# Graph attention on one core: larger of two exponentials for 1024 columns, three units turned by DMA, GpSimd normalises

### What is the reference?

```python
def _L0_gnn_ref(hidden, adj, W, b):
    hw = hidden[None, :, :] * W[:, None, :]
    e = jnp.einsum('knd,md->knm', hw, hidden) + b[:, None, None]
    e = jax.nn.leaky_relu(e, negative_slope=LEAKY_SLOPE)        # 0.2
    alpha = jnp.where(adj == 1, e[0], NEG_INF)
    ...
    alpha = jax.nn.softmax(alpha, axis=-1)
    return alpha @ hidden
x = _layernorm(x + _L0_gnn_ref(x, adj, L0_gnn_W, L0_gnn_b), axis=-1)
```

### What was edited?

- Three units of a tile are turned by the DMA instead of two, from one buffer `turn` instead of two in alternation; the third turned unit is mixed one slot later.
- For the first 1024 columns of a tile, leaky relu followed by exp is computed as the larger of exp(s + shift) and exp(5 s + steep): ScalarE takes both exponentials (one of 1024 columns into `flat`, two of 512 into PSUM), VectorE takes the maximum in PSUM. The relu and GpSimd's addition for this quarter go away, and so does VectorE's half of the addition for the last quarter, which GpSimd now does at full width.
- The last subtraction and multiplication of the layer norm move from VectorE to GpSimd; VectorE negates the mean for it. The tail stands two slots later.
- The first two adjacency tiles are loaded in quarters, those of the first between those of x.

```diff
-TURNED = 2
+TURNED = 3
+PEAKED = 2
-        turn = sb("turn", [P, 2, 2 * TURNED * BANK], f16)
+        turn = sb("turn", [P, 2 * TURNED * BANK], f16)
+        flat = sb("flat", [P, PEAKED * BANK], f32)
+        def turn_free(eng, i):
+            if not first(i):
+                eng.wait_ge(turned_in[(i - 1) % 2], 16 * ((i - 1) // 2 + 1))
-        LAST_LEAKY_LAG = 11
         T_LAG = 13
+        PEAK_EXP_LAG = EXP_LAG + 1
+        LARGER_LAG = PEAK_EXP_LAG + 1
...
             for c in range(QUARTERS):
                 sp.dma_start(x[:, n * c:n * c + n, :], ...).then_inc(x_loaded[c], 16)
-                if c == 1:
-                    sp.dma_start(adj[:, 0, 0:N // 2], ...).then_inc(adj_begun[0], 16)
-            ...
+                if c:
+                    begin_adj(0, c - 1)
+            begin_adj(0, QUARTERS - 1)
+            for c in range(QUARTERS):
+                begin_adj(1, c)
-            STORE_LAG = 6
+            STORE_LAG = 5
...
-                sp.dma_start_transpose(turned[:, s, :, :], turn[:, s, :]).then_inc(turned_in[s], 16)
+                sp.dma_start_transpose(turned[:, s, :, :], turn[:, :]).then_inc(turned_in[s], 16)
...
+            def normalise(i, s):
+                pool.wait_ge(rstd_ready, i + 1)
+                if not first(i, 2):
+                    pool.wait_ge(stored[s], 8 * (i - s))
+                settled(pool)
+                nc.gpsimd.tensor_scalar(normed[:, s, :], y[:, s, :], neg_mean[:, s:s + 1], rstd[:, s:s + 1],
+                                        ALU.add, ALU.mult).then_inc(norm_ready, 1)
...
-                        if exists(i) and not first(i, HEAD):
+                        if exists(i) and not first(i, HEAD) and c > 0:
                             leaky(i, s, c)
...
+            def exp_flat(i, s):
+                act.wait_ge(shift_ready, i + 1)
+                if not first(i, HEAD + 1):
+                    act.wait_ge(larger_ready, PEAKED * (i - HEAD))
+                nc.scalar.activation(flat[:, :], probs[:, s, 0:PEAKED * BANK], ACT.Exp, bias=shift[:, s:s + 1],
+                                     scale=1.0 / SCORE_SCALE).then_inc(flat_ready, 1)
...
+            def exp_unit(i, s, g):
+                wait_bank(act, i, g)
+                part = probs[:, s, g * BANK:g * BANK + BANK]
+                if g < PEAKED and not first(i, HEAD):
+                    act.wait_ge(steep_ready, i - HEAD + 1)
+                    bias, scale = steep[:, s:s + 1], (1.0 + KINK) / SCORE_SCALE
+                else:
+                    wait_leaky(i, g * BANK // HALF)
+                    bias, scale = shift[:, s:s + 1], 1.0 / SCORE_SCALE
+                nc.scalar.activation(trans_ps[:, bank(i, g), :], part, ACT.Exp, bias=bias,
+                                     scale=scale).then_inc(turn_exp_ready, 1)
...
                 if g < TURNED:
-                    act.wait_ge(turn_exp_ready, TURNED * i + g + 1)
-                    if not first(i, 2):
-                        act.wait_ge(turned_in[s], 8 * (i - s))
-                    out = turn[:, s, g * BANK:g * BANK + BANK]
+                    if g < PEAKED and not first(i, HEAD):
+                        act.wait_ge(larger_ready, PEAKED * (i - HEAD) + g + 1)
+                    else:
+                        act.wait_ge(turn_exp_ready, TURNED * i + g + 1)
+                    turn_free(act, i)
+                    out = turn[:, g * BANK:g * BANK + BANK]
...
-            def do_last_leaky(j, r):
-                ...
-                nc.vector.tensor_tensor(part, part, relu[:, 1, BANK:HALF], ALU.add).then_inc(last_leaky_ready, 1)
+            def do_larger(j, r, g):
+                i = due(j, r, LARGER_LAG + g)
+                if i is None or first(i, HEAD):
+                    return
+                dve.wait_ge(flat_ready, i - HEAD + 1)
+                dve.wait_ge(turn_exp_ready, TURNED * i + g + 1)
+                out = trans_ps[:, bank(i, g), :]
+                nc.vector.tensor_tensor(out, out, flat[:, g * BANK:g * BANK + BANK], ALU.max).then_inc(larger_ready, 1)
...
-                off, u = back_0(j, r, MIX_LAG + (8, 8, 8, 10, 10, 11)[step])
+                off, u = back_0(j, r, MIX_LAG + (10, 10, 10, 12, 12, 13)[step])
...
-            def do_norm(j, r):
-                ...
```

More of the change, by code:

```diff
@@ L102, in graph_attention @@
         shift = sb("shift", [P, 2], f32)
+        steep = sb("steep", [P, 2], f32)
+        neg_mean = sb("neg_mean", [P, 2], f32)
         part_sum = sb("part_sum", [P, 1], f32)
@@ L145, in graph_attention @@
         xwT_split = sem("xwT_split")
-        adj_begun = [sem(f"adj_begun{s}") for s in range(2)]
+        adj_begun = [[sem(f"adj_begun{s}{c}") for c in range(QUARTERS - 1)] for s in range(2)]
         bias_ready = sem("bias_ready")
@@ L155, in graph_attention @@
         leaky_ready = sem("leaky_ready")
-        last_leaky_ready = sem("last_leaky_ready")
         max_part_ready = sem("max_part_ready")
@@ L161, in graph_attention @@
         turn_exp_ready = sem("turn_exp_ready")
+        steep_ready = sem("steep_ready")
+        flat_ready = sem("flat_ready")
+        larger_ready = sem("larger_ready")
         turned_in = [sem(f"turned_in{s}") for s in range(2)]
@@ L207, in back @@
             return (r - lag) // UNITS, (r - lag) % UNITS
[L209 to L216, removed]
         def back_0(j, r, lag):
@@ L247, in wait_probT, with due @@
                 eng.wait_ge(mixed, UNITS * (k // UNITS_T) + t + (2 if t == UNITS_T - 1 else 1))
+        def due(j, r, lag, lag_0=None):
+            t = 2 * UNITS * j + r
+            if lag_0 is not None and t == lag_0:
+                return 0
+            i, u = divmod(t - lag, UNITS)
+            return i if u == 0 and 0 <= i < TILES and (lag_0 is None or i > 0) else None
+        def turn_free(eng, i):
+            if not first(i):
+                eng.wait_ge(turned_in[(i - 1) % 2], 16 * ((i - 1) // 2 + 1))
         def is_last(tile):
@@ L299, in graph_attention @@
         MIX_LAG = T_LAG + 2
-        NORM_LAG = MIX_LAG + 22
         X_RANGE_AT = (5, 9, 13)
@@ L312, in _, with begin_adj @@
             n = TILES // QUARTERS
+            def begin_adj(s, c):
+                cols = slice(HALF * c, HALF * c + HALF)
+                sp.dma_start(adj[:, s, cols], adj_rows[s, :, 0, cols])\
+                    .then_inc(adj_begun[s][c] if c < QUARTERS - 1 else adj_loaded[s], 16)
             for c in range(QUARTERS):
                 sp.dma_start(x[:, n * c:n * c + n, :], x_rows[:, n // 2 * c:n // 2 * c + n // 2, :, :]).then_inc(x_loaded[c], 16)
-                if c == 1:
[L316 to L319, removed]
-            STORE_LAG = 6
+                if c:
[4 more added lines that the diff above has]
+            STORE_LAG = 5
             TURN_LAG = 3
@@ L331, in pair @@
                     if exists(k):
-                        store(k, j - 3, s)
+                        store(k, j - 3 + s, 1 - s)
                     if exists(i - TURN_LAG):
@@ L378, in make_mask @@
                 cols = slice(HALF * c, HALF * c + HALF)
-                if first(i, 2) and c < 2:
-                    pool.wait_ge(adj_begun[s], 16)
+                if first(i, 2) and c < QUARTERS - 1:
+                    pool.wait_ge(adj_begun[s][c], 16)
                 elif c == 0 or first(i, 2):
@@ L389, in leaky @@
             def leaky(i, s, c):
[L390 to L393, removed]
+                part = probs[:, s, HALF * c:HALF * c + HALF]
+                pool.wait_ge(relu_ready, QUARTERS * HEAD + (QUARTERS - 1) * (i - HEAD) + c)
+                nc.gpsimd.tensor_tensor(part, part, relu[:, c % 2, :], ALU.add).then_inc(leaky_ready, 1)
             def deviation(i, s):
-                pool.wait_ge(eps_added, i + 1)
+                pool.wait_ge(eps_added, 2 * i + 2)
                 nc.gpsimd.tensor_tensor(rstd[:, s:s + 1], var_eps[:, s:s + 1], minus_half[:, :],
                                         ALU.pow).then_inc(rstd_ready, 1)
+            def normalise(i, s):
[5 more added lines that the diff above has]
+                                        ALU.add, ALU.mult).then_inc(norm_ready, 1)
             for c in range(QUARTERS):
@@ L412, in pair @@
                             make_mask(i + 1, 1 - s, c)
+                        if c == 1 and exists(i - 3):
+                            normalise(i - 3, 1 - s)
             for j in range(3):
@@ L422, in _ @@
             deviation(TILES - 1, 1)
+            normalise(TILES - 1, 1)
             pool.wait_ge(flag_ready, 1)
@@ L519, in transposes @@
             def transposes(j, r):
-                off, g = back_t(j, r, T_LAG)
+                off, g = back_0(j, r, T_LAG)
                 i = 2 * j + off
@@ L532, in mix @@
             def mix(j, r):
-                off, g = back_t(j, r, MIX_LAG)
+                off, g = back_0(j, r, MIX_LAG)
                 i = 2 * j + off
@@ L538, in mix @@
                     mix_unit(i, g)
-                    n = g - (UNITS - 3 if is_last(i) else UNITS - 2)
```

(82 more changed lines are left out.)

### What does the profiler show before the change?

How to read it: one execution, slowest core, us unless ns; L and a number is a source line. 1 busy time by engine, 2 the same in 40 slices (tenths; PEclk the granted TensorE clock), 3 DMA queues, 4 the chain that set the end, 5 groups by cost and what they waited for, 6 DMA issues and landing times.

```text
span 460.6 us, 11321 instructions
## 1 busy us (share of the span) xinstructions
PE 438.3 (95%) x3648; PEld 329.7 (72%) x3649; DVE 438.9 (95%) x891; ACT 416.9 (91%) x559; POOL 416.7 (90%) x294
## 2 busy tenths in 40 slices
PE   7769899999999999999999999999999999999884
PEld 6327677777777777777777777777777777777673
DVE  3989999999999999999999999999999999999983
ACT  4889799999999999999999999999999999999981
POOL 1549999999999999999999999999999999999820
PEclk9999999999999999999999999999999999999998
DMA  7983677576767865666777665667975676782220
GB/s 228 362 323 68 208 230 228 194 184 169 190 211 234 236 215 197 174 173 202 214 235 236 200 198 174 171 203 229 236 231 195 184 173 186 207 236 51 53 54 21
DMA packets 80951, 88.80 MB, mean 193 GB/s; under 512 B 68352, under 2 KB 76544, under 8 KB 76544
## 3 DMA queue, kind: packets, MB, share of 16 engines
q1 hardware_dynamic: 80224, 88.09, 63.3%
q10 hardware_dynamic: 672, 0.00, 0.1%
HBM read 69.21 MB, written 2.10 MB: 155 GB/s over the span
## 4 chain that ended last, share of the span: by engine, by line
PE 84%; DVE 5%; issue 5%; DMA 2%; ACT 2%; SPq 0%; POOL 0%; POOLq 0%; DVEq 0%; ACTq 0%
PE work_ps L545 22%; PE work_ps L528 16%; PE score_ps L482 11%; PE work_ps L547 11%; PE score_ps L491 11%; PE score_ps L483 11%; DMA x<-in_x 2%; DVE probs L917 1%; DVE probT_lo L866 1%; DVE probs L884 1%; DVE xwT_lo L815 1%; ACT probT_hi L757 0%; ACT probs L727 0%; DVE turn L866 0%; ACT work_ps L739 0%
## 5 line engine op out<-in xcount | busy, mean ns | idle before, releaser
L393 POOL TENSOR_TENSOR probs<-probs,relu 128x1024 f32<-128x1024 f32 x124 | 259.4, 2092 | 9.1 <-ACT relu L694 9.1
L386 POOL TENSOR_SCALAR mask<-adj 128x1024 bf16<-128x1024 int32 x128 | 147.3, 1152 | 14.8 <-DMA adj<-in_adj 14.8
L545 PE MATMUL work_ps<-xparts,probT_hi 128*128 128x257 f16 x768 | 149.6, 274 | 3.1 <-DVE probT_lo L866 3.1
L694 ACT ACTIVATE relu<-probs,relu_bias 128x1024 f32<-128x1024 f32 x124 | 142.0, 1145 | 0.5 <-DVE chunk_max L917 0.5
L547 PE MATMUL work_ps<-xparts,probT_lo 128*128 128x129 f16 x768 | 139.4, 218 | 0.0
L757 ACT ACTIVATE probT_hi<-work_ps 128x512 f16<-128x512 f32 x192 | 113.7, 594 | 22.4 <-PE work_ps L528 19.9
L866 DVE SCALAR_TENSOR_TENSOR probT_lo<-work_ps,probT_hi 128x512 f16<-128x512 f32 x192 | 131.0, 682 | 2.1 <-ACT probT_hi L757 1.5
L528 PEld LDWEIGHTS work_ps<-ident,probs 128*128 128x128 f32 x768 | 95.0, 141 | 35.7 <-ACT probs L727 0.4
L917 DVE CUSTOM_DVE_ANT_0 probs<-score_ps,mask,chunk_max 128x1024 f32<-128x1024 f32 x93 | 118.2, 1271 | 0.0
L528 PE MATMUL work_ps<-ident,probs 128*128 128x128 f32 x768 | 114.9, 273 | 0.2 <-DVE turn L866 0.2
L727 ACT ACTIVATE probs<-probs,shift 128x1024 f32<-128x1024 f32 x96 | 110.1, 1147 | 0.0
(11 more groups left out here) (75 smaller groups left out, 374.7 us busy)
## 6 DMA issues: line engine op xcount, KB each, us to landing
adj<-in_adj SPq DMA_DIRECT2D x30, 2048.0 KB, 7.8
adj<-in_adj SPq DMA_DIRECT2D x4, 1024.0 KB, 10.2
x<-in_x SPq DMA_DIRECT2D x4, 512.0 KB, 9.9
out<-normed SPq DMA_DIRECT2D x32, 64.0 KB, 5.5
turned<-turn SPq DMA_TRANSPOSE x32, 5.7
w_col<-in_L_gnn_W ACTq DMA_DIRECT2D x1, 2.0 KB, 4.7
b_all<-in_L_gnn_b ACTq DMA_DIRECT2D x1, 2.0 KB, 7.0
```

What stands on the lines that cost most here:

```text
L386: nc.gpsimd.tensor_scalar(mask[:, s, cols], adj[:, s, cols], -1.0, BIG, ALU.add, ALU.mult).then_inc(mask_ready, 1)
L393: nc.gpsimd.tensor_tensor(part, part, relu[:, c % 2, 0:width], ALU.add).then_inc(leaky_ready, 1)
L545: nc.tensor.matmul(mixed_ps[:, 0:2 * D + 1], hi, xparts[:, m, 0:2 * D + 1], start=begin, stop=False, skip_group_check=True)
L694: nc.scalar.activation(relu[:, c % 2, :], probs[:, off % 2, HALF * c:HALF * c + HALF], ACT.Relu, bias=relu_bias[:, :], scale=KINK).then_in ...
```

### What were the times without the change?

| what | value |
|---|---|
| median of three runs | 462.66 us |
| profiled execution, own time | 462.39 us |
| its span | 460.6 us |
| TensorE (PE) busy | 438.3 us, 95% |
| VectorE (DVE) busy | 438.9 us, 95% |
| ScalarE (ACT) busy | 416.9 us, 91% |
| GpSimd (POOL) busy | 416.7 us, 90% |

### What happened to the run time?

The kernel now needs 5.1% more time.

The changed kernel takes 486.71 us (median of four runs, 484.99 to 487.18) against 462.61 us (four runs of the kernel before): 1.051 times as long, 95% interval 1.049 to 1.054. The profiled execution has a span of 485.4 us.

The account below looks back on a forecast made before the run. The longest of several nearly equal engine loads, with floors near 12.6 us (ScalarE) and 12.7 (TensorE) plus some waits, sets a tile of about 12.85 us: 0.3 us less, 9 us in all, giving 453.5 us, range 445 to 467.

Parts of the forecast that it names:

- TensorE loses 0.44 us a tile and has a floor near 12.7 us: TensorE loses one unit of transposes per tile, 0.44 us or 13.6 us over 31 tiles; floor near 12.7 us.
- the 12.85 us that the prediction reckoned with: Forecast tile length in the middle of the span: about 12.85 us, 0.3 us less than before, partly waits of ScalarE.
- VectorE loses about half a microsecond, GpSimd about one, ScalarE gains about 0.1 us: Work per tile: VectorE about half a microsecond less, GpSimd roughly a microsecond less, ScalarE about 0.1 us more on 12.5 us.
- the single turn buffer: Next tile's high part waits for the DMA transpose, 7.5 to 8.2 us; with writing, a loop of 12 to 13.3 us.
- The strongest way to the other side: Transposes queued behind the 2 MB adjacency load land after 8.5 us or more; tile 13.4 us, time about 470 us.
- Head and tail unchanged within a microsecond: The stretches before and after the middle of the span were taken as unchanged within a microsecond.

### Why was the prediction wrong?

The main cause is the order of the work, not its amount. For every unit of 512 columns ScalarE makes an fp16 high part and VectorE the low part that is left over, after which the unit's PSUM bank is free; after the change the two engines wait for each other once a tile with no slack, in a ring. VectorE goes 8.34 us without a wait from the low part of the third unit turned by DMA to the low part of unit 6, which frees the bank that ScalarE's second steep exponential (exp(5 s + steep), new with the change) needs. From there ScalarE goes 5.47 us without a wait to the high part of the next tile's third turned unit, for which VectorE waits. With two handovers of 0.03 us that is 13.87 us, the length of a tile, where no engine is busy for more than about 13.0 us. The low part of unit 6 stands in VectorE's program behind the first maximum, which needs the first steep exponential; the high part of the third turned unit stands in ScalarE's program behind an exponential that it does not need. Two swaps of such neighbours, with the same instructions, show it. The low part ahead of the first maximum: 471.9 us instead of 486.7. The high part of the third turned unit ahead of an exponential on ScalarE: 478.2 us. Both: 457.6 us, 29 us less, more than the 24 us lost, and 0.990 times the kernel before (0.987 to 0.992).

Point by point:

- *TensorE loses 0.44 us a tile and has a floor near 12.7 us.* Right in kind, hidden by the ring, and the floor a little low: with both swaps TensorE is 99.4% busy and a tile usually takes 12.90 us, 0.34 us less than before, near the 12.85 us that the prediction reckoned with. (The tile before was 13.24 us from one y, the row result of a tile, to the next; 13.15, counted from weight loads, was a little low.)
- *VectorE loses about half a microsecond, GpSimd about one, ScalarE gains about 0.1 us.* Right for the work: busy share times tile gives VectorE 13.14 us before and 12.68 after, GpSimd 13.24 and 12.02 us. The maxima took 0.69 us each, as estimated. ScalarE went from 12.56 to 12.92 us in the changed kernel, 12.69 with both swaps.
- *What stands against it is the single turn buffer, from which the DMA transposes; the transpose of three units lands after 7.5 to 8.2 us, and the loop through it takes 12 to 13.3 us* (its terms add up to 13.2). Wrong for the changed kernel. The transpose landed after 4.6 us. Writing the three units took 4.95 us, as estimated (238.27 to 243.22), and the DMA was issued 2.0 us later (245.26), for which the prediction had no term: 11.6 us, well inside the tile. ScalarE waited 0.2 us in 100 us for it, and with the buffer doubled again the kernel took 485.7 us, its tile unchanged at 13.87 us. The loop shows only once the ring is gone: with both swaps ScalarE waited eight times for a transpose, 3.1 us in the whole kernel.
- *The strongest way to the other side is a loop of 13.4 us through that buffer.* A loop did set the tile, but another one. This is the step that failed: the prediction looked for loops only at the DMA, took the longest engine's load as the tile, and put the handovers between VectorE and ScalarE at nothing. It did not follow the new stage (exponential, maximum, high part, low part) through the programs of the two engines, where each handover takes the other's queue as it stands. What the runs showed in its place is the ring of 13.87 us, 1.02 us a tile above the forecast of 12.85.
- *Head and tail unchanged within a microsecond.* Wrong by less: 1.6 us more ahead of the y of tile 1, 4.7 us more behind that of tile 29. With both swaps the stretch behind it is 27.0 us, against 26.6 before and 31.3 in the changed kernel, so most of that loss went with the order too. The head was not taken apart.

The trace after had the sign of it. The page Perfetto Trace Analysis of the Trainium skill says under Engine Utilization that in a well-optimized kernel at least one engine should approach full utilization. Here it agrees: 94, 91, 93 and 87% in the middle of the changed kernel, against 100% on TensorE before. In the changed kernel the low part of unit 6 had its input at 234.79 us, when ScalarE's high part ended, and started at 236.32 us, behind the first maximum; to swap these two in VectorE's queue was worth 14.8 us. The page PSUM — Partial Sum Buffer of the Trainium skill (Engine vs sequencer instructions) calls the queues of ScalarE, VectorE and GpSimd strict FIFO, and the trace agrees.

The chain of work that ended last, as the profile gives it, was no help: it gave GpSimd 33% and TensorE 22%, but VectorE and ScalarE, which closed the ring, only 8 and 3%. GpSimd stood idle 15 us in 100 us waiting for ScalarE. And the wait of TensorE's mix (its product of the transposed weights with x) for y, 0.36 us a tile, which looked like a link of the ring, was a symptom: mixing one slot later took the wait away and left 486.9 us.

### What carries over to other kernels?

When a change takes work off the fullest engines and adds a handover between two of them, write down both programs around it and add up the ring: from the instruction one engine waits for, through its queue to the one it releases, and back. If the sum is longer than any engine's load, the sum is the forecast. Cutting one ring may leave the next one: here rings of 13.87, 13.70, 13.58 and 13.40 us were found, each under a different order of the same instructions. When no engine is full after a change, look for two waits, once each per round, that point at each other, and test by swapping neighbours in one queue: work stays, order moves, and a wait that vanishes without moving the time was only a symptom.

### What did the runs show of the hardware that was not expected?

- What a DMA transpose took from issue to landing. Two units, in the kernel before: 6.1 us in the middle, issued 4.8 us after a 2 MB adjacency load (230.49 and 235.29 us), and 3.6 to 3.9 us for the last three, when no such load ran. Three units, in the changed kernel: 4.6 us in the middle, issued at 231.35 us, when the load issued at 223.38 us had landed 7.7 us later, and 4.5 and 4.6 us without a load near the end; with both swaps, where the tiles are shorter, 4.6 to 6.9 us. So a load in flight seems to cost more (some 2.5 us) than a third unit (some 0.9 us); that was not tested by itself, and the very last transpose of the changed kernel took 6.5 us with no load running, which is not explained.
- The same VectorE instruction takes up to three times as long while GpSimd works. In the kernel before, the normalisation of 128 columns took 986 to 994 ns in the ten tiles from 60 to 200 us, where GpSimd was busy nearly without a gap (148.6 us of the 150 from 50 to 200 us), and 337 to 349 ns all four times behind 440 us, where GpSimd was all but idle; the addition of 512 columns with both inputs in SBUF took 1246 ns on average from 200 to 300 us, and 0.68 and 0.67 us the two times that GpSimd stood idle beside it (56.79 and 440.15 us). The page SBUF — State Buffer of the Trainium skill (Summary: rules for kernel authors) says that when VectorE is in a two-port mode, or has two SBUF inputs while the GpSimd instruction reads SBUF, the second of the two to issue is blocked until the first is done. The rows agree with it; which condition held for the normalisation they do not show. So some 1.2 us a tile of what the change took off VectorE (1246 and 990 ns against 0.67 and 0.34 us) was time lost beside GpSimd. The maximum of 512 columns that came in, with one input in PSUM, took 694 ns, with GpSimd busy 87% of that stretch.
